# Attention over 32 images: exponentials times token-major input, then W_out W_v on the result

## The chip, the cores and the metric

The kernel runs on one core of one Trainium2 chip. The metric is device microseconds of that core for one whole call, median of several runs. Lower is better.

## The reference, cut to what matters

```
x: (32, 256, 32, 32) f32        # B, C, H, W; 1024 tokens per image, 256 channels
q, k, v = split(w_in @ x + b_in)              # 1x1 convolutions
scores  = einsum('bchw,bcHW->bhwHW', q, k) / sqrt(256)
h       = einsum(softmax(scores over HW), v)
out     = w_out @ h + b_out + x
```

All arithmetic is f32. Both kernels fold the weights first: the scores come from x^T A x with A = W_k^T W_q plus bias terms, and W_out W_v is one 256x256 matrix, so that q, k and v are never made one by one.

## The kernel before

Each f32 operand of TensorE is kept as two fp32r tiles, hi (rounded) and lo (the rest), and a product is three matmuls per 128 rows of contraction: lo*hi, hi*lo, hi*hi (`PASSES`). Five engines run in order of their own programs and meet at semaphores. Engines: PE is TensorE, ACT ScalarE, DVE VectorE, POOL GpSimd, SP the engine that issues most DMAs.

An image ("batch") has two halves of 512 queries, j = 0 and 1. TensorE's program for batch b (`batch`, at the end) is, with the number of matmuls:

- `scores(b, 0)`: 8 tiles (128 keys x 512 queries) of 6 matmuls, 48 in all
- `values(b-1, 1)`: 48 matmuls into the two banks `pv`, exponentials times v
- `scores(b, 1)`: 48 matmuls
- `values(b, 0)`: 48 matmuls
- `project(b+1)`: 12 tiles of 6 matmuls: 4 tiles of g = A x (512 columns wide) and 8 tiles of v (258 columns: 256 channels of W_out W_v x and two columns for the key bias)

Scores and projections share a ring of four PSUM banks. For each half ACT takes the score tiles out of PSUM into s (`take_scores`, L402), adding the key bias sk. DVE follows with a running maximum over key tiles (`max_step_of`, L489 and L493), then `maximum_everywhere` (transposes and small reductions, L498 to L518) and subtracts the maximum in four chunks (L570). ACT makes the exponentials (`exp_chunk`, L409) and their rounded copy e_hi (`round_p`, L416), and POOL makes e_lo (`split_p`, L289) and the sums of the exponentials (L301, L307). DVE turns the sums into reciprocals (`divide`) and multiplies the `pv` banks by them (`scale_output`, L597). POOL adds the residual (L313) and SP stores. Each projection tile is rounded by ACT (`round_proj`: g L388, v L393, sk L391) and its remainder is made by DVE (`split_proj`: g L584, v L588). `ACT_ORDER` and `DVE_ORDER` interleave these by hand with the exponentials of the second half; other orders serve batch 0.

The next batch's first scores need `proj_out`, that is the g tiles with both parts. The loops run over batches 1 to 30, two per iteration; batches 0 and 31 are written out, and the last half has a tail of its own (`values_tail`, `tail_sum_step`, `finish_tail`, `add_last`).

Of the kernel before, what the change touches and what calls it, by code (L numbers as in the profile page):

```python
# [24 lines left out]
F32 = mybir.dt.float32  # L25
F32R = mybir.dt.float32r
# [5 lines left out]
def attention_program(nc, x, w_in, b_in, w_out, b_out, out):  # L32
# [15 lines left out]
    VW = C + 2  # L48
    LINE = 512
    VROW = C + LINE // 4  # L50
# [4 lines left out]
    PROJ = GT + KT  # L55
    MAXES = KT - 1
    assert HALVES == 2 and B % 2 == 0 and SCORES % RING == 0 and PROJ % RING == 0


    PROJECTIONS = []  # L60
    for th in range(HALVES):
        PROJECTIONS += [("g", th, cb) for cb in range(CB)]
        PROJECTIONS += [("v", th, kt) for kt in range(KT // HALVES * th, KT // HALVES * (th + 1))]


    SCALES = 4
    DIVIDE = SCALES + CB

    ACT_ORDER = "E0 E1 R0 E2 R1 E3 P0 P1 P2 R2 P3 P4 P5 R3"
    DVE_ORDER = "M0 M1 M2 M3"

    ACT_ORDER_FIRST = "P0 E0 P1 P2 E1 P3 R0 P4 P5 P6 P7 E2 P8 R1 P9 E3 P10 P11 R2 R3"
    DVE_ORDER_FIRST = "M0 P0 M1 P1 P2 M2 P3 P4 P5 M3 P6 P7"

    assert CHUNKS == 4 and CB == 2 and PROJ >= 10

    PROJECTIONS_FIRST = [p for p in PROJECTIONS if p[0] == "g"] + [p for p in PROJECTIONS if p[0] == "v"]  # L80

    def order(text):
        steps = [(step[0], int(step[1:])) for step in text.split()]
        done = sum(kind == "P" for kind, _ in steps)
        return steps + [("P", t) for t in range(done, PROJ)]

    def proj_at(b, r):
        return (PROJ + SCORES) * b + r  # L90

    def score_at(b, j, kt):
        return (PROJ + SCORES) * b + PROJ + KT * j + kt

# [10 lines left out]
    b_out_v = b_out.rearrange("(t p) -> p t", p=P)  # L105

    with ExitStack() as ctx:
# [10 lines left out]
        win = sb("win", [P, 3 * CB, C])  # L118
        wout = sb("wout", [P, CB, C])
# [12 lines left out]
        wv = {p: sb(f"wv_{p}", [P, CB, VROW], F32R) for p in ("hi", "lo")}  # L132
# [10 lines left out]
        v = [{p: sb(f"v{i}_{p}", [P, KT, C], F32R) for p in ("hi", "lo")} for i in range(2)]  # L143
        sk = sb("sk", [P, KT])

        s = [sb(f"s{j}", [P, KT, QH]) for j in range(HALVES)]
        e = {p: sb(f"e_{p}", [P, KT, QH], F32R) for p in ("hi", "lo")}
# [27 lines left out]
        ones_ready = sem("ones_ready")  # L175
        x_loaded = [sem(f"x_loaded{th}") for th in range(HALVES)]
# [5 lines left out]
        wout_t_full = sem("wout_t_full")  # L182
        wout_t_ready = sem("wout_t_ready")
# [14 lines left out]
        ring_full = sem("ring_full")  # L198
        scores_out = sem("scores_out")
        proj_hi = sem("proj_hi")  # L200
        proj_out = sem("proj_out")
# [35 lines left out]
        def _(sp):  # L237
# [16 lines left out]
            load_half(0, 0)  # L254
            sp.dma_start(wout[:], w_out_v).then_inc(wout_loaded, 16)
            sp.dma_start(win[:, 2 * CB:, :].rearrange("p (n t) c -> p n t c", t=CB),
                         w_in_v[:, 2:]).then_inc(wv_loaded, 16)
            load_half(0, 1)
            sp.dma_start(bv_row[:], b_in[2 * C:3 * C].unsqueeze(0).broadcast_to([P, C])).then_inc(bv_loaded, 16)
            load(1)  # L260

            def batch(b):
                store(b - 1, 0)
                load(b + 1)
                store(b - 1, 1)
# [13 lines left out]
        def _(pool):  # L279
            def split_x(b, th):  # L280
                part = slice(th * QH, (th + 1) * QH)
                pool.wait_ge(x_hi, HALVES * b + th + 1)
                nc.gpsimd.tensor_tensor(xs["lo"][:, :, part], raw[:, :, part],  # L283
                                        xs["hi"][:, :, part].bitcast(F32), ALU.subtract).then_inc(x_lo, 1)

# [32 lines left out]
            for p in ("hi", "lo"):  # L318
                nc.gpsimd.memset(wv[p][:, :, C + 1:VW].bitcast(F32), 0.0).then_inc(consts_ready, 1)
# [3 lines left out]
            for th in range(HALVES):  # L323
                split_x(0, th)

            def batch(b, par, first=False, last=False):
                h = HALVES * b
                if not first:
                    add_residual(b - 1, 0, 1 - par)
                if first:  # L330
                    pool.wait_ge(e_lo, 1)
                for c in range(1 if first else 0, CHUNKS):
                    split_p(h, 0, c)
                if not first:
                    add_residual(b - 1, 1, 1 - par)
                    sum_chunk(h, 0, 1)
                if not last:
                    for th in range(HALVES):
                        split_x(b + 1, th)
                if first:  # L340
                    sum_chunk(h, 0, 1)
                for c in range(2, CHUNKS):
                    sum_chunk(h, 0, c)
                sum_pair(h)
# [23 lines left out]
        def _(act):  # L368
            def round_x(b, th):
# [3 lines left out]
                wait(act, ring_full, score_at(b - 1, th, KT - 1) + 1)  # L373
                nc.scalar.copy(xs["hi"][:, :, part], raw[:, :, part]).then_inc(x_hi, 1)  # L374

            def keep_residual(b, par):
# [3 lines left out]
                for cb in range(CB):  # L380
# [3 lines left out]
            def round_proj(b, par, t, tiles=PROJECTIONS):  # L384
                act.wait_ge(ring_full, proj_at(b, t) + 1)
                kind, th, i = tiles[t]
                if kind == "g":
                    nc.scalar.activation(g["hi"][:, i, th * QH:(th + 1) * QH], ring[t % RING][:], ACT.Identity,  # L388
                                         bias=gq[:, i:i + 1]).then_inc(proj_hi, 1)
                else:  # L390
                    nc.scalar.activation(sk[:, i:i + 1], ring[t % RING][:, C:C + 1], ACT.Identity,  # L391
                                         bias=cqk[:, 0:1]).then_inc(sk_ready, 1)
                    nc.scalar.copy(v[par]["hi"][:, i, :], ring[t % RING][:, 0:C]).then_inc(proj_hi, 1)  # L393

            def take_scores(b, j, kt):
                if kt == 0:
# [3 lines left out]
                    act.wait_ge(sk_ready, KT * (b + 1))  # L400
                act.wait_ge(ring_full, score_at(b, j, kt) + 1)
                nc.scalar.activation(s[j][:, kt, :], ring[kt % RING][:], ACT.Identity,  # L402
                                     bias=sk[:, kt:kt + 1]).then_inc(scores_out, 1)
# [28 lines left out]
            for t in range(PROJ):  # L432
                round_proj(0, 0, t, PROJECTIONS_FIRST)
            act.wait_ge(fb_ready, 1)
            keep_residual(0, 0)

            def batch(b, par, first=False, last=False):
                h = HALVES * b
                for kt in range(KT):
                    take_scores(b, 0, kt)  # L440

                early = RING if first else 0
                for kt in range(early):
                    take_scores(b, 1, kt)
# [6 lines left out]
                else:  # L451
                    exponentials(h, 0)
                for kt in range(early, KT):
                    take_scores(b, 1, kt)
                    if not first and kt < 2:
                        round_p(h, 0, CHUNKS - 2 + kt)
                if not last:
                    for th in range(HALVES):
                        round_x(b + 1, th)
                if last:  # L460
                    for c in range(CHUNKS):
                        exp_chunk(h + 1, 1, c)
                        round_p(h + 1, 1, c)
                else:
                    for kind, n in order(ACT_ORDER_FIRST if first else ACT_ORDER):
                        if kind == "E":
                            exp_chunk(h + 1, 1, n)
                        elif kind == "R":
                            round_p(h + 1, 1, n)
                        else:  # L470
                            round_proj(b + 1, 1 - par, n)
# [10 lines left out]
        def _(dve):  # L482
# [61 lines left out]
            def tail_invert(h, j):  # L544
                dve.wait_ge(den_full, j + 1)
                nc.vector.reciprocal(r[:], ring[2 + j][:, 0:QB]).then_inc(r_ready, 1)
# [32 lines left out]
            def split_proj(b, par, t, tiles=PROJECTIONS):  # L579
                dve.wait_ge(proj_hi, PROJ * b + t + 1)  # L580
                kind, th, i = tiles[t]
                if kind == "g":
                    part = slice(th * QH, (th + 1) * QH)
                    nc.vector.scalar_tensor_tensor(  # L584
                        out=g["lo"][:, i, part], in0=ring[t % RING][:], scalar=gq[:, i:i + 1],
                        in1=g["hi"][:, i, part].bitcast(F32), op0=ALU.add, op1=ALU.subtract).then_inc(proj_out, 1)
                else:
                    nc.vector.tensor_tensor(v[par]["lo"][:, i, :], ring[t % RING][:, 0:C],  # L588
                                            v[par]["hi"][:, i, :].bitcast(F32),
# [320 lines left out]
```

## Time and profile before

| | |
|---|---|
| median of 3 runs | 1772.15 us (1772.14 to 1772.81) |
| profiled execution, its own time | 1771.84 us |
| its span | 1770.0 us |
| PE busy | 1764.0 us, 100% |
| DVE, ACT, POOL busy | 1384.1 (78%), 1177.6 (67%), 1440.4 us (81%) |

The span runs from the first to the last instruction; 1.84 us lie around it. A row's start is in microseconds from the span's start. Matmuls are pipelined, so that one lasts 0.39 us on its row while the next starts 0.23 us after it. In merged rows ("x2") the length runs from the first start to the last end.

### The profile page before, as it was taken

The page shows a single profiled execution, that of the slowest core. Times are in us where ns is not written, and L with a number is a line of the kernel's source. Part 1 is how long each engine was busy: PE and PEld are TensorE (multiplying, and loading weights), DVE is VectorE, ACT ScalarE, POOL GpSimd, SP SyncE. Part 2 cuts the span into 40 slices and gives each one's busy share as a digit, 9 for nine tenths or more (in the row PEclk, how much of TensorE's full clock was granted, in tenths as well). Part 3 has the DMA queues.
Part 4 walks back from the last instruction along what each step waited for, and adds up shares of the span by engine and source line. Part 5 has one row for each costly group of instructions (what it writes and reads, how often), then busy time and mean ns, then how long its engine had stood idle before and what let it go on. Part 6 is the DMA issues. An engine that isn't in the chain of part 4 may idle for free.

```text
span 1770.0 us, 27870 instructions
## 1 busy us (share of the span) xinstructions
PE 1764.0 (100%) x8508; PEld 1490.9 (84%) x8508; DVE 1384.1 (78%) x2570; ACT 1177.6 (67%) x1793; POOL 1440.4 (81%) x645
## 2 busy tenths in 40 slices
PE   9999999999999999999999999999999999999998
PEld 8888888888888888888888888888888888888887
DVE  6877877778877778777787777877778877788778
ACT  5767666666666766767667667666676666666664
POOL 1998777987779877789777897777977779877787
PEclk9999999999999999999999999999999999999999
DMA  2011111011110011110111101101011110111100
GB/s 75 11 39 48 47 41 42 15 45 47 47 36 26 34 47 47 36 41 19 47 47 36 47 12 47 47 36 47 12 47 47 46 37 19 40 47 47 36 24 36
DMA packets 36353, 68.51 MB, mean 39 GB/s; under 512 B 2800, under 2 KB 3184, under 8 KB 36336
## 3 DMA queue, kind: packets, MB, share of 16 engines
q1 hardware_dynamic: 35520, 68.03, 11.1%
q10 hardware_dynamic: 816, 0.27, 0.1%
q8 instruction: 9, 0.15, 0.0%
q14 instruction: 8, 0.07, 0.0%
HBM read 34.74 MB, written 33.55 MB: 39 GB/s over the span
## 4 chain that ended last, share of the span: by engine, by line
PE 98%; POOL 1%; DVE 1%; issue 0%; ACT 0%; POOLq 0%; DVEq 0%
PE ring L732 59%; PE pv L806 38%; POOL e_lo L289 1%; POOL dsum L301 0%; PE ring L768 0%; PE pv L825 0%; PE pv L815 0%; POOL e_lo L294 0%; POOL o L313 0%; DVE s L570 0%; PE ring L851 0%; PE mb L815 0%; POOL dsum L307 0%; ACT e_hi L416 0%; PE ring L856 0%
## 5 line engine op out<-in xcount | busy, mean ns | idle before, releaser
L289 POOL TENSOR_TENSOR e_lo<-s,e_hi 128x1024 fp32r<-128x1024 f32 x254 | 603.7, 2411 | 297.1 <-ACT e_hi L416 297.1
L402 ACT ACTIVATE s<-ring,sk 128x512 f32<-128x512 f32 x512 | 352.6, 691 | 258.4 <-PE ring L732 256.9
L409 ACT ACTIVATE s<-s 128x1024 f32<-128x1024 f32 x256 | 271.2, 1059 | 254.5 <-DVE s L570 250.3
L806 PE MATMUL pv<-e_hi,v_lo 128*128 128x512 f32 x1008 | 392.2, 389 | 0.0
L806 PE MATMUL pv<-e_hi,v_hi 128*128 128x512 f32 x1008 | 392.1, 389 | 0.0
L806 PE MATMUL pv<-e_lo,v_hi 128*128 128x512 f32 x1008 | 392.1, 389 | 0.0
L493 DVE TENSOR_TENSOR mx<-mx,s 128x512 f32<-128x512 f32 x384 | 268.1, 698 | 111.4 <-ACT s L402 105.8
L732 PE MATMUL ring<-x_hi,g_lo 128*128 128x512 f32 x1024 | 315.7, 389 | 0.0
L732 PE MATMUL ring<-x_lo,g_hi 128*128 128x512 f32 x1024 | 315.5, 389 | 0.0
L732 PE MATMUL ring<-x_hi,g_hi 128*128 128x512 f32 x1024 | 315.3, 389 | 0.0
L301 POOL TENSOR_TENSOR dsum<-dsum,s 128x1024 f32<-128x1024 f32 x126 | 304.0, 2412 | 13.8
L570 DVE TENSOR_TENSOR s<-s,mb 128x1024 f32<-128x1024 f32 x256 | 295.7, 1216 | 2.2
L416 ACT CAST e_hi<-s 128x1024 fp32r<-128x1024 f32 x256 | 268.9, 1051 | 0.3
L732 PEld LDWEIGHTS ring<-x_lo,g_hi 128*128 128x128 f32 x1024 | 192.2, 188 | 40.3
L732 PEld LDWEIGHTS ring<-x_hi,g_hi 128*128 128x128 f32 x1024 | 192.2, 188 | 40.2
L806 PEld LDWEIGHTS pv<-e_hi,v_lo 128*128 128x128 f32 x1008 | 189.2, 188 | 39.5 <-POOL e_lo L289 0.2
L806 PEld LDWEIGHTS pv<-e_hi,v_hi 128*128 128x128 f32 x1008 | 189.2, 188 | 39.4
L806 PEld LDWEIGHTS pv<-e_lo,v_hi 128*128 128x128 f32 x1008 | 189.2, 188 | 39.2
L732 PEld LDWEIGHTS ring<-x_hi,g_lo 128*128 128x128 f32 x1024 | 190.1, 188 | 37.7
L584 DVE SCALAR_TENSOR_TENSOR g_lo<-ring,gq,g_hi 128x512 fp32r<-128x512 f32 x128 | 95.9, 751 | 160.2 <-ACT g_hi L388 160.2
L283 POOL TENSOR_TENSOR x_lo<-raw,x_hi 128x1024 fp32r<-128x1024 f32 x64 | 153.3, 2416 | 7.4 <-ACT x_hi L374 7.2
L301 POOL TENSOR_TENSOR dsum<-s 128x1024 f32<-128x1024 f32 x63 | 151.8, 2409 | 0.0
(96 smaller groups left out, 2361.9 us busy)
## 6 DMA issues: line engine op xcount, KB each, us to landing
raw<-in_x SPq DMA_DIRECT2D x64, 512.0 KB, 4.6
out<-o SPq DMA_DIRECT2D x63, 512.0 KB, 2.8
win<-in_L_conv_w_in SPq DMA_DIRECT2D x1, 512.0 KB, 3.7
wout<-in_L_conv_w_out SPq DMA_DIRECT2D x1, 256.0 KB, 6.3
win<-in_L_conv_w_in SPq DMA_DIRECT2D x1, 256.0 KB, 6.5
out<-o SPq DMA_DIRECT2D x1, 256.0 KB, 2.3
out<-o ACTq DMA_DIRECT2D x1, 256.0 KB, 2.7
bv_row<-in_L_conv_b_in SPq DMA_DIRECT2D x1, 128.0 KB, 6.9
```

The lines of the kernel that those rows point to most:

```text
L283: nc.gpsimd.tensor_tensor(xs["lo"][:, :, part], raw[:, :, part], xs["hi"][:, :, part].bitcast(F32), ALU.subtract).then_inc(x_lo, 1)
L289: nc.gpsimd.tensor_tensor(e["lo"][:, part, :], s[j][:, part, :], e["hi"][:, part, :].bitcast(F32), ALU.subtract).then_inc(e_lo, 1)
L301: nc.gpsimd.tensor_tensor(dsum2[:], a, s[j][:, CHUNK * c:CHUNK * (c + 1), :], ALU.add).then_inc(sum_step, 1)
L402: nc.scalar.activation(s[j][:, kt, :], ring[kt % RING][:], ACT.Identity, bias=sk[:, kt:kt + 1]).then_inc(scores_out, 1)
L409: nc.scalar.activation(s[j][:, part, :], s[j][:, part, :], ACT.Exp, scale=SCALE).then_inc(exp_done, 1)
L416: nc.scalar.copy(e["hi"][:, part, :], s[j][:, part, :]).then_inc(e_hi, 1)
L493: nc.vector.tensor_tensor(mx[:], mx[:], s[j][:, kt, :], ALU.max).then_inc(max_step, 1)
L570: nc.vector.tensor_tensor(part, part, mb[:].unsqueeze(1).broadcast_to([P, CHUNK, QH]), ALU.subtract).then_inc(sub_done, 1)
L584: nc.vector.scalar_tensor_tensor(out=g["lo"][:, i, part], in0=ring[t % RING][:], scalar=gq[:, i:i + 1], in1=g["hi"][:, i, part].bitcast(F3 ...
L732: last = nc.tensor.matmul(dst, stationary(a, cb), moving(m_, cb), start=(i == 0), stop=(i == len(steps) - 1))
L806: last = nc.tensor.matmul(pv[ob][:], v[par][a][:, kt, ob * P:(ob + 1) * P], e[m_][:, kt, :], start=(kt == 0 and i == 0), stop=(kt == KT - ...
```

## The change

The second factor of the attention product becomes x itself, token-major: a second copy of the input, `x_tok` (batch, token, channel), is handed to the kernel beside x, as is the transpose of W_out. Exponentials times x gives u (256 channels x 512 queries of each half), and W_out W_v is applied to u afterwards. So:

- `project` keeps the 4 g tiles and loses the 8 v tiles. `outputs(b, j)` is new: 2 tiles of 6 matmuls of 512 columns for each half, into ring banks, after the scores of the same half of the next batch.
- u is taken out of `pv` as hi by ACT (`round_u`) and lo by DVE (`split_u`), two of each for a half; `scale_output` now reads the ring bank of the output product.
- x_tok is loaded for each batch by SP (1 MB), rounded by ACT in two pieces (`round_tokens`), and POOL makes its lo part in two pieces (`split_tokens`).
- the key bias is no longer a column of the v product: DVE multiplies each 128x256 token tile by a row `u_row` with a running sum to one column (`key_bias_step`, 8 a batch, each waiting for the one before), and adds a constant (`key_bias`). They stand between the maximum steps of the second half.
- ACT's and DVE's written orders are gone: in every batch ACT makes all exponentials and rounded copies of the second half, then rounds the 4 g tiles, then u; DVE subtracts all four chunks and then splits g and u. `scale_output` moves behind `maximum_everywhere`.

The core of the diff, in the order SP, POOL, ACT, DVE, PE:

```diff
+            def load_tokens(b, home=tok):
+                sp.dma_start(home[:], x_tok_v[b]).then_inc(tok_loaded, 16)
             def batch(b):
                 store(b - 1, 0)
                 load(b + 1)
+                sp.wait_ge(xt_lo, HALVES * (b + 1))
+                load_tokens(b + 1)
                 store(b - 1, 1)
...
             def batch(b, par, first=False, last=False):
                 h = HALVES * b
+                split_tokens(b, par, tok_first if first else tok)
                 if not first:
                     add_residual(b - 1, 0, 1 - par)
...
+            def round_u(h, cb, banks=pv):
+                act.wait_ge(pv_done, CHUNKS * (h + 1))
+                wait(act, out_full, CB * h)
+                nc.scalar.copy(u["hi"][:, cb, :], banks[cb][:]).then_inc(u_hi, 1)
...
                 if not last:
                     for th in range(HALVES):
                         round_x(b + 1, th)
+                    for th in range(HALVES):
+                        round_tokens(b + 1, 1 - par, th)
+                for c in range(CHUNKS):
+                    exp_chunk(h + 1, 1, c)
+                    if c > 0:
+                        round_p(h + 1, 1, c - 1)
+                round_p(h + 1, 1, CHUNKS - 1)
+                if not last:
+                    for t in range(GT):
+                        round_g(b + 1, t)
+                for cb in range(CB):
+                    round_u(h, cb)
...
+            def key_bias_step(b, kt, home=tok):
+                dve.wait_ge(tok_loaded, 16 * (b + 1))
+                wait(dve, sk_step, KT * b + kt)
+                nc.vector.scalar_tensor_tensor(
+                    out=products[:], in0=home[:, kt, :], scalar=1.0, in1=u_row[:],
+                    op0=ALU.mult, op1=ALU.mult, accum_out=sk_sum[:, kt:kt + 1]).then_inc(sk_step, 1)
...
                 for kt in range(1, KT):
                     max_step_of(b, 1, kt)
+                    if not first and kt <= CB:
+                        split_u(h - 1, kt - 1)
+                    if not last and kt >= KT // 2:
+                        for n in range(2):
+                            key_bias_step(b + 1, 2 * (kt - KT // 2) + n)
+                if not last:
+                    key_bias(b + 1, 1 - par)
                 maximum_everywhere(h + 1)
+                if not first:
+                    for ob in range(CB):
+                        scale_output(b - 1, 1, ob)
+                for c in range(CHUNKS):
+                    subtract_max(h + 1, 1, c)
...
+                    for t in range(GT):
+                        split_g(b + 1, t)
+                    for cb in range(CB):
+                        split_u(h, cb)
...
             def scores(b, j, kt):
                 if j == 0 and kt < RING:
-                    pe.wait_ge(proj_out, PROJ * b + PROJ - RING + kt + 1)
+                    pe.wait_ge(g_out, GT * b + kt + 1)
+                    if kt < CB:
+                        pe.wait_ge(g_out, GT * b + CB)
...
             def batch(b, par, first=False, last=False):
                 for kt in range(KT):
                     scores(b, 0, kt)
                 if not first:
+                    outputs(b - 1, 0)
                     values(b - 1, 1, 1 - par)
                 for kt in range(KT):
                     scores(b, 1, kt)
+                if first:
+                    pe.wait_ge(wv_ready, CB)
+                else:
+                    outputs(b - 1, 1)
                 values(b, 0, par)
                 if not last:
-                    for t in range(PROJ):
-                        project(b + 1, 1 - par, t)
+                    for t in range(GT):
+                        project(b + 1, t)
```

In batch 0 the W_out W_v product stands among the first scores, and the token tiles and key bias of batch 0 come before them. In the tail, `outputs` of the last first half stands ahead of the last chunk of the last product, and `outputs_tail` follows it.

## Rows read from the trace of the kernel before

**Rows 1.** The page: span, busy time, share of the chain that ended last.
```profile
span 1770.0 us, 27870 instructions
...
PE 1764.0 (100%) x8508; PEld 1490.9 (84%) x8508; DVE 1384.1 (78%) x2570; ACT 1177.6 (67%) x1793; POOL 1440.4 (81%) x645
...
PE 98%; POOL 1%; DVE 1%; issue 0%; ACT 0%; POOLq 0%; DVEq 0%
```

**Rows 2.** Timeline of PE in one batch: start, length, line, tiles, count.
```profile
865.96 0.39 PE L806 MATMUL pv<-e_hi,v_lo 128*128 128x512 f32 x1
...
876.84 0.62 PE L732 MATMUL ring<-x_hi,at_lo 128*128 128x512 f32 x2
...
879.55 0.40 PE L732 MATMUL ring<-wv_hi,x_lo 128*128 128x258 f32 x2
...
882.43 0.63 PE L732 MATMUL ring<-x_hi,at_lo 128*128 128x512 f32 x2
```

**Rows 3.** Timeline of PE: first score matmul of batch 1 and of batch 31.
```profile
66.60 0.62 PE L732 MATMUL ring<-x_hi,g_lo 128*128 128x512 f32 x2
...
1709.45 0.63 PE L732 MATMUL ring<-x_hi,g_lo 128*128 128x512 f32 x2
```

**Rows 4.** Groups by line: POOL's split, and DVE's and ACT's work for the v tiles.
```profile
L283 POOL TENSOR_TENSOR x_lo<-raw,x_hi 128x1024 fp32r<-128x1024 f32 x64 | 153.3, 2416 | 7.4 <-ACT x_hi L374 7.2
...
L588 DVE TENSOR_TENSOR v_lo<-ring,v_hi 128x256 fp32r<-128x256 f32 x256 | 108.0, 422 | 52.9 <-ACT v_hi L393 52.8
...
L393 ACT CAST v_hi<-ring 128x256 fp32r<-128x256 f32 x256 | 97.0, 379 | 0.0
L584 DVE SCALAR_TENSOR_TENSOR g_lo<-ring,gq,g_hi 128x512 fp32r<-128x512 f32 x128 | 95.9, 751 | 160.2 <-ACT g_hi L388 160.2
...
L391 ACT ACTIVATE sk<-ring,cqk 128x1 f32<-128x1 f32 x256 | 70.0, 274 | 20.6 <-PE ring L732 19.0
```

**Rows 5.** Timeline of DVE after the second half's scores of one batch.
```profile
866.97 0.70 DVE L493 TENSOR_TENSOR mx<-mx,s 128x512 f32<-128x512 f32 x1 [0.66 <-ACT s L402]
867.70 0.72 DVE L498 STREAM_TRANSPOSE mx_t<-mx 128x512 f32<-128x512 f32 x1
...
871.56 4.62 DVE L570 TENSOR_TENSOR s<-s,mb 128x1024 f32<-128x1024 f32 x4
```

**Rows 6.** Timeline of DVE: two independent instructions, and two where the second waits.
```profile
858.51 1.29 DVE L597 TENSOR_TENSOR o<-pv,rb 128x512 f32<-128x512 f32 x2
...
861.03 1.43 DVE L493 TENSOR_TENSOR mx<-mx,s 128x512 f32<-128x512 f32 x2
```

**Rows 7.** Timeline of ACT: score copies, exponentials and rounded copies.
```profile
866.15 0.69 ACT L402 ACTIVATE s<-ring,sk 128x512 f32<-128x512 f32 x1 [0.67 <-PE ring L732]
...
872.82 2.19 ACT L409 ACTIVATE s<-s 128x1024 f32<-128x1024 f32 x2 [4.09 <-DVE s L570]
...
905.82 2.19 ACT L409 ACTIVATE s<-s 128x1024 f32<-128x1024 f32 x2 [3.90 <-DVE s L570]
...
911.71 0.67 ACT L402 ACTIVATE s<-ring,sk 128x512 f32<-128x512 f32 x1
912.28 1.04 ACT L416 CAST e_hi<-s 128x1024 fp32r<-128x1024 f32 x1
913.22 0.69 ACT L402 ACTIVATE s<-ring,sk 128x512 f32<-128x512 f32 x1
```

**Rows 8.** Timeline of ACT and DVE: the first two g tiles, back to back.
```profile
11.75 1.26 ACT L388 ACTIVATE g_hi<-ring,gq 128x512 fp32r<-128x512 f32 x2 [0.57 <-PE ring L856]
...
12.56 1.41 DVE L584 SCALAR_TENSOR_TENSOR g_lo<-ring,gq,g_hi 128x512 fp32r<-128x512 f32 x2 [2.58 <-ACT g_hi L388]
```

**Rows 9.** Timeline of DVE in batch 0: maximum steps 4 to 7, second half.
```profile
49.03 3.11 DVE L493 TENSOR_TENSOR mx<-mx,s 128x512 f32<-128x512 f32 x4 [1.57 <-ACT s L402]
```

**Rows 10.** Timeline of ACT's queue: the last DMA issued.
```profile
1766.86 0.37 ACTq L479 DMA_DIRECT2D out<-o  x1
```

**Rows 11.** DMA issues by line: count, KB each, median us to landing.
```profile
raw<-in_x SPq DMA_DIRECT2D x64, 512.0 KB, 4.6
```

More of the change, by code:

```diff
@@ L54, in attention_program, with score_slot, scores_of @@
     GT = HALVES * CB
-    PROJ = GT + KT
     MAXES = KT - 1
[L57 to L93, printed above, removed]
+    assert HALVES == 2 and B % 2 == 0 and CHUNKS == 4 and CB == 2 and RING == 4 and KT == 8
+    G_TILES = [(th, cb) for th in range(HALVES) for cb in range(CB)]
+    G_SLOT = (0, 1, 2, 3)
+    OUT_SLOT = ((0, 1), (2, 3))
+    def score_slot(j, kt):
+        return (CB * j + kt) % RING
+    def scores_of(b, j, kt):
+        return SCORES * b + KT * j + kt
     def wait(eng, sem, count):
@@ L333, in batch @@
                     split_p(h, 0, c)
+                if first:
+                    for th in range(HALVES):
+                        split_x(b + 1, th)
+                for c in range(1, CHUNKS):
+                    sum_chunk(h, 0, c)
+                sum_pair(h)
+                if not first and not last:
+                    for th in range(HALVES):
+                        split_x(b + 1, th)
                 if not first:
                     add_residual(b - 1, 1, 1 - par)
[L336 to L344, printed above, removed]
                 if last:
@@ L395, in take_scores, with round_tokens, round_g @@
-            def take_scores(b, j, kt):
+            def round_tokens(b, par, th, home=tok):
+                part = slice(th * KT // HALVES, (th + 1) * KT // HALVES)
+                act.wait_ge(tok_loaded, 16 * (b + 1))
+                wait(act, pv_done, CHUNKS * HALVES * (b - 1))
+                nc.scalar.copy(xt[par]["hi"][:, part, :], home[:, part, :]).then_inc(xt_hi, 1)
+            def round_g(b, t):
+                act.wait_ge(g_full, GT * b + t + 1)
+                th, i = G_TILES[t]
+                nc.scalar.activation(g["hi"][:, i, th * QH:(th + 1) * QH], ring[G_SLOT[t]][:], ACT.Identity,
+                                     bias=gq[:, i:i + 1]).then_inc(g_hi, 1)
@@ L459, in batch @@
                         round_x(b + 1, th)
-                if last:
[L461 to L471, printed above, removed]
+                    for th in range(HALVES):
+                        round_tokens(b + 1, 1 - par, th)
[9 more added lines that the diff above has]
+                    round_u(h, cb)
+                if last:
+                    for cb in range(CB):
+                        act.wait_ge(pv_tail, cb + 1)
+                        act.wait_ge(out_full, CB * (h + 1))
+                        nc.scalar.copy(u["hi"][:, cb, :], ring[cb][:]).then_inc(u_hi, 1)
             batch(0, 0, first=True)
@@ L577, in split_first @@
                                         ALU.subtract).then_inc(e_lo, 1)
[L579 to L589, printed above, removed]
-                                            ALU.subtract).then_inc(proj_out, 1)
@@ new lines, in outputs_tail, with step @@
+            def outputs_tail(h):
+                def step(ob, cb, a, m_, start=False, stop=False):
+                    return nc.tensor.matmul(pv[ob][:], wv[a][:, cb, ob * P:(ob + 1) * P], u[m_][:, cb, :],
+                                            start=start, stop=stop)
+                pe.wait_ge(u_lo, CB * h)
+                pe.wait_ge(u_hi, CB * h + 1)
+                for ob in range(CB):
+                    step(ob, 0, "lo", "hi", start=True)
+                    step(ob, 0, "hi", "hi")
+                pe.wait_ge(u_lo, CB * h + 1)
+                for ob in range(CB):
+                    step(ob, 0, "hi", "lo")
+                pe.wait_ge(u_hi, CB * h + 2)
+                for ob in range(CB):
+                    step(ob, 1, "lo", "hi")
+                    step(ob, 1, "hi", "hi")
+                    if ob == 0:
+                        pe.wait_ge(u_lo, CB * h + 2)
+                    step(ob, 1, "hi", "lo", stop=True).then_inc(out_full, 1)
@@ L871, in batch @@
                     scores(b, 0, kt)
+                    if first and kt == KT // 2:
+                        pe.wait_ge(wout_t_loaded, 16)
+                        pe.wait_ge(wv_loaded, 16)
+                        pe.wait_ge(u_row_ready, 1)
+                        for c in range(CB):
+                            full = weights(pv[c][:, 0:C], lambda t: wv_in(t, c), lambda t: wout_t[:, t, :])
+                        full.then_inc(wv_full, 1)
                 if not first:
+                    outputs(b - 1, 0)
                     values(b - 1, 1, 1 - par)
```

341 lines of the change are left out of this document (193 added, 148 removed).

## The prediction

> **What bounds the kernel now.** I read the page first: its chain that ended last is TensorE for 98% of 1770.0 us, and TensorE is busy for all but 6 us [rows 1]. A busy TensorE says little by itself, since its rows overlap; so I went to its timeline and looked at the distance from start to start. The 48 matmuls of a values block start 10.88 us before the next block (865.96 to 876.84), 0.2267 us each [rows 2]. The 24 matmuls of 258 columns in the first v group take 2.88 us (879.55 to 882.43), 0.120 us each [rows 2]. A batch before has 216 wide and 48 narrow ones: 216 x 0.2267 + 48 x 0.120 = 54.73 us. The first scores of batch 1 and of batch 31 lie 30 batches apart, (1709.45 - 66.60) / 30 = 54.76 us each [rows 3]. So TensorE never waits in the steady batches, and its matmul count is the time. POOL follows at 45 us a batch (1440.4 / 32), DVE at 43, ACT at 37 [rows 1].
>
> **What TensorE saves.** It loses 48 narrow matmuls a batch (5.76 us) and gains 24 wide ones (5.44 us): 240 x 0.2267 = 54.41 us, 0.35 us less than the measured batch. That is the floor, and 30 x 0.35 = 10.5 us over the steady batches is the whole prize.
>
> **What the other engines get.** POOL gains two splits of 2.42 us for the tokens: about 50 of 54.4 us [rows 1, 4]. I laid its work out against the batch: it still waits for e_hi at the start of the first half's exponentials for some 2 us, and its e_lo parts are ready more than 10 us before TensorE reads them, so it sets nothing. Were that cover gone, each microsecond would go on the batch. ACT loses 8 v copies and 8 sk copies (8 x (0.379 + 0.274) = 5.2 us [rows 4]) and gains two token copies of about 1.04 us and four u copies of about 0.69 us, as its copies of those sizes take [rows 7]: 4.8 us. DVE loses 8 x 0.422 = 3.4 us and gains four u splits of about 0.7 us and the key bias. None of the three becomes the bound by its sum. What matters is where the work stands.
>
> **The chain that closes the batch.** Before, the g tiles are rounded and split in between the exponentials of the second half. Afterwards ACT rounds the first g tile only when all exponentials and rounded copies of that half are done, and DVE splits behind that. The next batch's first score matmul needs two g tiles split. So a second path runs from the end of scores(b, 1) to the next scores, beside the 54.41 us of matmuls. Up to the end of those scores TensorE has done 156 wide matmuls, 48 + 12 + 48 + 48: 35.36 us after the batch's first score. From there (times from the end of the second half's scores):
>
> 1. Before, the last maximum step starts at 1.01 (866.97 against 865.96), the transpose at 1.74 and the first subtraction at 5.60 (871.56) [rows 2, 5].
> 2. Eight key bias steps now stand among maximum steps 4 to 7. Call the distance from one such step to the next, which waits for it, K. Independent instructions of 0.69 us on DVE start 0.60 us apart, dependent ones of 0.70 us 0.73 us apart [rows 6]; so one round of a maximum step and two bias steps lasts 0.60 + K + (K - 0.13). ACT's score copies come every 1.36 us (6 x 0.2267), the last at 0.19 [rows 2, 7], so step 4 can start at about -3.05, the u splits fitting in the rounds before it. Step 7 starts at -3.05 + 3 x (0.47 + 2K), and the transpose 0.60 + 2K + 0.08 (the small key_bias) behind it: at -0.96 + 8K.
> 3. K is not in the trace: no row has a 128x256 multiply from two SBUF tiles with a running sum. From below: the v split of the same 128x256 size takes 0.422, with 0.03 of hand-over 0.45 [rows 4, 6]. From above: a scalar-tensor-tensor of twice the width takes 0.751, so 0.78 [rows 4]. I take 0.53: the lower row's 0.42, the 0.03, and 0.08 for bringing out the sum, nearer the low end since the work is half as wide as the upper row's. The transpose then starts at 3.28, 1.54 later than before.
> 4. Two scale_outputs now stand between the maximum and the subtraction: two starts of 0.60 less 0.12 of the hand-over they cover [rows 6]: 1.09. First subtraction at 5.60 + 1.54 + 1.09 = 8.23.
> 5. The first exponential starts 1.26 later (871.56 to 872.82 [rows 5, 7]).
> 6. In the other half ACT already runs four exponentials with two rounded copies among them in this order, 5.89 us (905.82 to 911.71), and a rounded copy takes its turn in 0.94 (912.28 to 913.22) [rows 7]. Two more copies: first g copy at 5.89 + 1.90 = 7.79.
> 7. Two g copies and two splits overlap: second copy 0.57 after the first, 0.69 long, then 0.10 for the hand-over and the split in front, and 0.75 for its split: 2.11 [rows 8]. About 0.15 to TensorE, an estimate; together with step 6, 9.90 + 0.15.
>
> Sum: 35.36 + 8.23 + 1.26 + 10.05 = 54.90 us. In general the batch is 50.66 + 8K, or 54.41 if that is more: TensorE waits before the first scores of each batch from K = 0.47 on, and at 0.53 it waits 0.49 us. The gain is eaten: 54.90 - 54.76 = +0.14 a batch, 30 x 0.14 = +4.2 us.
>
> The other new waits I cost at nothing. Score tiles 2 and 3 of the second half wait for scale_output of the first, due 24.5 + 2.7 us into the batch and done at about 17.7; outputs wait for u, split some 4 us before they are due; the g tiles wait for x_lo, done about 5 us early. Behind each of these TensorE would hold everything else, so if one were late its lateness would be added to the batch.
>
> A rule of the Trainium skill speaks against the key bias step. "Vector Engine (DVE) Microarchitecture Reference", section "Points that are easy to get wrong", says that a scalar-tensor-tensor instruction with two SBUF sources that are not bf16 runs at half rate, as no read port is left for the accumulator. No run here shows such an instruction; by the rule K would lie near the upper bound, and the batch near 57 us.
>
> **Ends.** Batch 0: TensorE no longer makes 8 v tiles ahead of the first scores (5.8 us), but batch 0's key bias (8 x 0.53 us on DVE) stands before the third g tile, and W_out W_v moves among the scores; I take the second half's maximum step 4 as 4 us earlier than 49.03 [rows 9], so 45.0. From step 4 the same path runs without scale_output: 3 x 1.53 + 0.60 + 1.06 + 0.08 + 3.86 + 1.26 + 10.05 = 21.5, so batch 1 starts at about 66.5 against 66.60 [rows 3]. TensorE, done with the g tiles about 16.3 us after the second half's scores, idles there for some 10 us; its granted clock, full in every slice before, may fall: 0 to 2.7 us (two score tiles at half rate); I take 1.
>
> Tail: from batch 31's first score to the last DMA issue is 57.41 us before (1709.45 to 1766.86 [rows 3, 10]). Afterwards 48.96 us of matmuls to the end of values(31, 0) (216 x 0.2267), 36 more to the third chunk (8.2), 12 for the outputs of half 0 (2.7), 6 (1.4), about 1.0 for the last sums on DVE, which scales half 0 first, 0.2, 6 (1.4), 12 outputs (2.7), then 1.7 for scaling and adding: 68.3. That is +10.9.
>
> Sum on the span: -0.1 + 1 + 10.9 + 4.2 = +16.0, 1786.0 us; with the 1.84 us around it, and the median 0.31 above the profiled time, 1788 us.
>
> **Rivals.** Differences under 0.2% (3.5 us) can't be told from none.
> - Forecast, 0.54: the chain closes the batch. K from 0.48 to 0.62: 54.50 to 55.62 us a batch, 1776 to 1810.
> - TensorE stays the bound, 0.22. K is 0.47 or less, or my hand-overs are too long by half a microsecond. For it: the sums of steps 4 and 7 are rough, and the margin is 0.49 us. Then 30 x -0.35 = -10.5 and +11.8 at the ends: 1773, the same. It decides as soon as the chain is under 19.05 us from the end of the scores.
> - Faster, 0.12: matmul count decides at the ends as well, since the next g tiles of batch 0 come out before TensorE runs dry, within 16.3 us of the scores instead of 26. Then all 1536 narrow matmuls (184.3 us) give way to 768 wide ones (174.1): 1762. Against it: ACT takes the last four score tiles of batch 0 only behind the first half's exponentials [rows 9].
> - The key bias costs what the double-width row costs, 0.06: K = 0.78, 56.9 us a batch, 1848. For it: the sum over a row is extra work; against it: only half as many elements pass. The half-rate rule named above, of the Trainium skill's "Vector Engine (DVE) Microarchitecture Reference", would end here.
> - Tokens come late, 0.06. SP issues the token load behind a store and two loads, at about 22 us of the batch; a load of half a megabyte lands in 4.6 us [rows 11], so three of that rate in a row land at 28 to 34, and the first bias step wants them at 32.9. Two microseconds late would be 30 x 2 more: about 1848.
>
> **Numbers.** Likeliest 1788. Its own range is 1776 to 1810. For 8 in 10 I go from 1767, which takes in the unmoved case and part of the faster one, to 1820 (K = 0.65, 55.86 us a batch). Faster 0.12, same 0.22, slower 0.66.
>
> **What would show it.** Right: first scores of neighbouring batches 54.9 us apart; a wait of TensorE's weight load of about half a microsecond on DVE's g_lo once a batch; the second half's first subtraction 8.2 us after its scores; a hole of 10 us in TensorE before batch 1. Wrong: 54.4 apart with no such wait (K small), over 56 (K large), or DVE waiting for the token DMA. POOL as the releaser of TensorE would break the argument itself.

## The result and the profile after

The median is 2177.71 us (four runs, 2177.47 to 2177.99) against 1772.14 for the kernel before on the same chip: a ratio of 1.2288 [1.2267, 1.2309], so 23% slower. The forecast was 1788, with 1767 to 1820 as its wide range. Slower was right; the size was not. The profiled span is 2176.0 us, 406.0 more than before [rows 1]. The page, in the order of [rows 1]: busy times, the granted clock by slices, then the chain that ended last by engine.

```profile
span 2176.0 us, 27258 instructions
...
PE 1842.7 (85%) x7732; PEld 1498.6 (69%) x7732; DVE 1775.1 (82%) x2987; ACT 1173.0 (54%) x1473; POOL 1601.0 (74%) x706
...
PEclk9799999999999999999999999999999999999999
...
PE 51%; DVE 21%; issue 20%; ACT 7%; DVEq 1%; ACTq 1%; POOL 0%; POOLq 0%
```

TensorE's share of the chain fell from 98% to 51%. The waits of PE (us in total, times, longest) tell what it waits for. Its timeline tells where: the first scores of batch 1 and of batch 31, as in [rows 3], and of one batch from the middle.

```profile
PE ring L789 <- DVE g_lo L612: 282.4, 32, 20.9
...
PE ring L789 <- DVE o L639: 44.7, 30, 1.5
```

```profile
80.75 1.22 PE L789 MATMUL ring<-x_hi,g_lo 128*128 128x512 f32 x2 [20.88 <-DVE g_lo L612]
...
1024.13 1.22 PE L789 MATMUL ring<-x_hi,g_lo 128*128 128x512 f32 x2 [8.62 <-DVE g_lo L612]
...
1029.22 0.63 PE L789 MATMUL ring<-x_hi,g_lo 128*128 128x512 f32 x2
...
1079.84 0.73 PE L789 MATMUL ring<-x_hi,at_lo 128*128 128x512 f32 x2 [1.49 <-DVE o L639]
...
1091.48 1.22 PE L789 MATMUL ring<-x_hi,g_lo 128*128 128x512 f32 x2 [8.61 <-DVE g_lo L612]
...
2102.87 1.19 PE L789 MATMUL ring<-x_hi,g_lo 128*128 128x512 f32 x2 [8.72 <-DVE g_lo L612]
```

So the place is the forecast's: once a batch, ahead of the first scores, on the split of the g tiles. But the wait is 8.6 us and not 0.49. A second wait, which the forecast did not name, stands at 1079.84: the third g tile waits 1.49 us until `scale_output` has read its ring bank. It adds nothing to the batch, since ScalarE rounds the first g tile only at 1089.30. The books of the 406 us, with [rows 3] and [rows 10]: the first score of batch 1 comes at 80.75 instead of 66.60, +14.15; the next 30 batches take (2102.87 - 80.75) / 30 = 67.40 instead of 54.76, +379.27; from batch 31's first score to the last DMA issue it is 70.25 instead of 57.41, +12.84. Together +406.26. The last DMA issue:

```profile
2173.12 0.37 ACTq L508 DMA_DIRECT2D out<-o  x1
```

Why TensorE waits shows in the groups by line (busy us, mean ns of one, idle before):

```profile
L620 DVE SCALAR_TENSOR_TENSOR products<-tok,u_row 128x256 f32<-128x256 f32 x248 | 431.2, 1739 | 4.5
...
L620 DVE SCALAR_TENSOR_TENSOR products<-s,u_row 128x256 f32<-128x256 f32 x8 | 3.4, 424 | 0.7
...
L285 POOL TENSOR_TENSOR x_lo<-raw,x_hi 128x1024 fp32r<-128x1024 f32 x63 | 161.8, 2589 | 8.1 <-DVE x_lo L666 8.0
```

The same instruction, a key bias step, takes 424 ns in the eight steps for batch 0, during which POOL stands idle (its row of 17.66 below waits for them), and 1739 ns on average in the 248 steps for the later batches. The forecast took 0.42. DVE does not wait for a semaphore there (4.5 us of idle time for all 248): it is busy, and slow. The timelines of DVE and of POOL side by side say when.

```profile
1058.80 0.70 DVE L522 TENSOR_TENSOR mx<-mx,s 128x512 f32<-128x512 f32 x1 [0.49 <-ACT s L417]
1059.41 2.60 DVE L620 SCALAR_TENSOR_TENSOR products<-tok,u_row 128x256 f32<-128x256 f32 x1
1061.94 0.07 DVE L620 DVE_READ_ACCUMULATOR products<-tok,u_row 128x1 f32 x1
1062.05 2.51 DVE L620 SCALAR_TENSOR_TENSOR products<-tok,u_row 128x256 f32<-128x256 f32 x1
...
1074.19 0.41 DVE L620 SCALAR_TENSOR_TENSOR products<-tok,u_row 128x256 f32<-128x256 f32 x1
...
1074.64 0.43 DVE L620 SCALAR_TENSOR_TENSOR products<-tok,u_row 128x256 f32<-128x256 f32 x1
...
1075.25 0.71 DVE L527 STREAM_TRANSPOSE mx_t<-mx 128x512 f32<-128x512 f32 x1
...
1080.30 4.60 DVE L599 TENSOR_TENSOR s<-s,mb 128x1024 f32<-128x1024 f32 x4
```

```profile
17.66 4.67 POOL L293 TENSOR_TENSOR xt_lo<-s,xt_hi 128x1024 fp32r<-128x1024 f32 x2 [5.66 <-DVE products L620]
...
1059.33 2.40 POOL L311 TENSOR_TENSOR dsum<-s 128x1024 f32<-128x1024 f32 x1
1061.88 4.95 POOL L311 TENSOR_TENSOR dsum<-dsum,s 128x1024 f32<-128x1024 f32 x2
1066.91 1.35 POOL L317 TENSOR_TENSOR dsum<-dsum 128x512 f32<-128x512 f32 x1
1068.21 5.16 POOL L285 TENSOR_TENSOR x_lo<-raw,x_hi 128x1024 fp32r<-128x1024 f32 x2
1080.46 2.41 POOL L323 TENSOR_TENSOR o<-o,res 128x1024 f32<-128x1024 f32 x1 [7.09 <-DVE o L639]
```

The step that starts at 1059.41 ends at 1062.01, 0.28 behind the end of POOL's instruction of 1059.33; the step of 1062.05 ends at 1064.56, about where the first of POOL's next two must end. POOL is idle from 1073.4 to 1080.46, and the last two steps, at 1074.19 and 1074.64, take 0.41 and 0.43. The maximum steps between, which have one source in PSUM (mx), keep their 0.70 throughout. The whole trace says the same. Of the 256 steps, 69 meet no POOL instruction, and they take 0.40 to 0.43. The other 187 take 0.87 to 2.62, and each of them ends 0.28 to 0.29 behind the end of a POOL instruction that it overlaps. So the theory: **a DVE instruction with two SBUF sources stands still while a GpSimd tensor instruction runs**, and its recorded length holds the wait. The Trainium skill, "SBUF — State Buffer", section "Who interferes with whom", says that a VectorE instruction with two SBUF inputs contends with a GpSimd instruction that reads SBUF, and calls the pair of ports that the two share an exclusive lock. The rows above agree, 0.41 against 2.60.

The wait has a second cost. Busy time of PE with its matmuls, of PEld, DVE, ACT and POOL, then granted clock and DMA, in three stretches around one wait:

```profile
1015.50:1024.00 8.50, 0.01 (x1) 0.00 (x0) 3.38 (x5) 8.50 (x11) 6.63 (x4) 0.69 0.16 62
1024.00:1029.00 5.00, 4.87 (x12) 3.82 (x13) 3.20 (x6) 2.01 (x4) 5.00 (x3) 0.50 0.02 5
1029.00:1078.00 49.00, 49.00 (x218) 40.53 (x216) 43.99 (x79) 24.85 (x31) 36.41 (x17) 1.00 0.16 54
```

After 8.5 us without a matmul TensorE starts at a granted clock of 0.50, the 1.2 GHz level, and keeps it for 12 matmuls: 5.09 us from 1024.13 to 1029.22 instead of 12 x 0.2267 = 2.72, so 2.37 lost in each batch.

Put into the forecast's formula: the second half's scores end at 1061.88 (ScalarE's last score copy, at 1062.07, less the 0.19 of step 2), so the transpose is 13.37 later, where step 2 had -0.96 + 8K. K is 1.79 in this batch, not 0.53. Then 50.66 + 8 x 1.79 + 2.37 = 67.35, and 67.40 was measured.

### The profile page after: what moved, and what is told of

Same layout as the page of the kernel before. It is cut to its first block, busy times and chain, and to the rows that moved or that the text cites. A ratio compares the mean times of both kernels' runs of the same rounds, so it can differ in the third digit from the quotient of the medians.

```text
span 2176.0 us, 27258 instructions
## 1 busy us (share of the span) xinstructions
PE 1842.7 (85%) x7732; PEld 1498.6 (69%) x7732; DVE 1775.1 (82%) x2987; ACT 1173.0 (54%) x1473; POOL 1601.0 (74%) x706
## 4 chain that ended last, share of the span: by engine, by line
PE 51%; DVE 21%; issue 20%; ACT 7%; DVEq 1%; ACTq 1%; POOL 0%; POOLq 0%
PE ring L789 34%; PE pv L904 16%; DVE products L620 11%; DVE s L599 3%; ACT s L424 3%; ACT e_hi L431 2%; DVE g_lo L612 1%; DVE m L541 1%; DVE mx_t L527 1%; DVE mb L529 1%; DVE o L639 1%; ACT s L417 1%; ACT g_hi L402 1%; DVE mb L538 1%; DVE mx L522 1%
## 5 line engine op out<-in xcount | busy, mean ns | idle before, releaser
L789 PE MATMUL ring<-x_hi,g_lo 128*128 128x512 f32 x1024 | 351.6, 427 | 282.4 <-DVE g_lo L612 282.4
L620 DVE SCALAR_TENSOR_TENSOR products<-tok,u_row 128x256 f32<-128x256 f32 x248 | 431.2, 1739 | 4.5
L323 POOL TENSOR_TENSOR o<-o,res 128x1024 f32<-128x1024 f32 x63 | 151.8, 2410 | 345.0 <-DVE o L639 345.0
L904 PE MATMUL pv<-e_hi,xt_lo 128*128 128x512 f32 x1008 | 392.2, 389 | 0.0
L904 PE MATMUL pv<-e_hi,xt_hi 128*128 128x512 f32 x1008 | 392.1, 389 | 0.0
L904 PE MATMUL pv<-e_lo,xt_hi 128*128 128x512 f32 x1008 | 392.1, 389 | 0.0
L789 PE MATMUL ring<-x_lo,g_hi 128*128 128x512 f32 x1024 | 339.9, 415 | 0.0
L904 PEld LDWEIGHTS pv<-e_hi,xt_lo 128*128 128x128 f32 x1008 | 189.2, 188 | 39.5 <-POOL e_lo L299 0.2
L904 PEld LDWEIGHTS pv<-e_hi,xt_hi 128*128 128x128 f32 x1008 | 189.2, 188 | 39.3
L904 PEld LDWEIGHTS pv<-e_lo,xt_hi 128*128 128x128 f32 x1008 | 189.2, 188 | 39.2
```

Source lines behind the costliest of these rows:

```text
L323: nc.gpsimd.tensor_tensor(o[j][:], o[j][:], res[par][:, :, j * QH:(j + 1) * QH], ALU.add).then_inc(o_ready, 1)
L620: nc.vector.scalar_tensor_tensor(out=products[:], in0=home[:, kt, :], scalar=1.0, in1=u_row[:], op0=ALU.mult, op1=ALU.mult, accum_out=sk_s ...
L789: last = nc.tensor.matmul(dst, stationary(a, cb), moving(m_, cb), start=(i == 0), stop=(i == len(steps) - 1))
L904: last = nc.tensor.matmul(pv[ob][:], xt[par][a][:, kt, ob * P:(ob + 1) * P], e[m_][:, kt, :], start=(kt == 0 and i == 0), stop=(kt == KT - ...
```

## The experiments

Two theories stood against the blocking by GpSimd: that the running sum makes the instruction slow, and that the second half's new order on ScalarE costs the time. The runs take the parts apart. Their edits are cut to the lines that matter. Ratios are to the kernel before on the same chip.

**1. The row in PSUM.** ScalarE copies `u_row` into a free part of the bank of `mb`; the key bias steps read it there. The steps and their places stay.

```diff
+row_ps = mb[:, QUADS * QB:QUADS * QB + C]
+nc.scalar.copy(row_ps, u_row[:]).then_inc(row_copied, 1)   # ScalarE, among the second half's scores
-out=products[:], in0=home[:, kt, :], scalar=1.0, in1=u_row[:],
+out=products[:], in0=home[:, kt, :], scalar=1.0, in1=row_ps,
```

> The changed kernel, with the row that the tokens are multiplied by copied by ScalarE into a free part of a PSUM bank once a batch, so that each of VectorE's key bias steps reads one SBUF and one PSUM tile, as nearly all of its other steps do; same steps, same places, same sums. Theory A (a VectorE instruction with two SBUF sources waits for the tensor instruction that GpSimd is running): the step falls from 1.74 us on average to the 0.42 that it takes while GpSimd is idle, 0.45 from step to step; the chain after the second half's scores falls under the matmuls, the batch is 54.4 us, TensorE does not fall to its lower clock, and the time is 1770 to 1780. Rival B (multiplying with a running sum is slow by itself): no change, 2150 to 2180. Rival C (reading the token tile beside ScalarE's copies and the DMA is what is slow): no change either, for the token tile is still read from SBUF.

Measured: 1880.75 us, 1.0608 [1.0591, 1.0626]. The groups by line give the step, and DVE's timeline and then POOL's what was left over.

```profile
L628 DVE SCALAR_TENSOR_TENSOR products<-tok,mb 128x256 f32<-128x256 f32 x248 | 103.1, 416 | 4.7
```

```profile
1040.90 2.33 DVE L634 TENSOR_SCALAR sk<-sk_sum,cqk 128x8 f32<-128x8 f32 x1
```

```profile
1038.24 4.96 POOL L313 TENSOR_TENSOR dsum<-dsum,s 128x1024 f32<-128x1024 f32 x2
```

The step fell from 1739 to 416 ns by the move of one source, beside the same GpSimd work: all 248 overlap a POOL instruction, and none takes more than 0.42. The time missed the expectation by some 100 us, since the wait moved (run 5 tests this): `key_bias`, eight numbers wide with one SBUF source and an SBUF result, took 0.23 us in the changed kernel where GpSimd was idle (1075.11 there) and takes 2.33 here, ending at 1043.23 where POOL's pair ends (1043.20). An instruction of one source can be blocked as well. The same section of "SBUF — State Buffer" in the Trainium skill names the tensor-scalar form as one that can enter a mode of two ports and then contends with GpSimd; the 2.33 agrees.

**2. No key bias steps after batch 0.** This leaves out the key bias of batches 1 to 31 (batch 0's serves for all) and keeps the new orders of ACT and DVE. POOL's and ACT's waits for the steps go with them.

```diff
-pool.wait_ge(sk_step, KT * (b + 1))
+pool.wait_ge(sk_step, KT)
-act.wait_ge(sk_ready, b + 1)
+act.wait_ge(sk_ready, 1)
-                        for n in range(2):
-                            key_bias_step(b + 1, 2 * (kt - KT // 2) + n)
-                if not last:
-                    key_bias(b + 1, 1 - par)
-                                     bias=sk[par][:, kt:kt + 1])
+                                     bias=sk[0][:, kt:kt + 1])
```

> The changed kernel without the key bias steps of batches 1 to 31: their scores take the key bias of batch 0 (left out: the right bias of these batches). It tells what the rest of the change costs. Theory: with the steps gone the chain from the second half's scores to the next g tiles is about 18.0 us, under the 19.05 that the matmuls leave, so the batch is 54.4 us and the ends cost what they were priced at: 1768 to 1778. Rival: the order in which ScalarE rounds g behind all exponentials costs by itself, the batch stays over 55 us and the time over 1790.

Measured: 1772.31 us, 1.0001 [0.9992, 1.0011]. TensorE's first scores of batches 1 and 31, and the last DMA issue:

```profile
64.96 1.22 PE L784 MATMUL ring<-x_hi,g_lo 128*128 128x512 f32 x2 [6.41 <-DVE g_lo L612]
...
1699.65 0.62 PE L784 MATMUL ring<-x_hi,g_lo 128*128 128x512 f32 x2
```

```profile
1767.22 0.37 ACTq L508 DMA_DIRECT2D out<-o  x1
```

A batch is (1699.65 - 64.96) / 30 = 54.49 us, the floor of 54.41 within 0.08; the tail is 67.57, +10.16. So everything of the change but the key bias comes out even with the kernel before, and ScalarE's order by itself costs nothing in the steady batches.

**3. The multiply without its sum.** It leaves out the sum over the row, and with it the right key bias.

```diff
-nc.vector.scalar_tensor_tensor(out=products[:], in0=home[:, kt, :], scalar=1.0, in1=u_row[:],
-    op0=ALU.mult, op1=ALU.mult, accum_out=sk_sum[:, kt:kt + 1])
+nc.vector.tensor_tensor(products[:], home[:, kt, :], u_row[:], ALU.mult)
```

> The changed kernel with the steps of batches 1 to 31 as plain multiplies of the same two SBUF tiles, without the sum (left out: the right key bias of these batches, which comes from batch 0's sums). Theory A (two SBUF sources against GpSimd): nothing changes, about 1.7 us a step and 2140 to 2180 us. Rival B (the running sum is slow): 0.4 us a step and 1770 to 1790.

Measured: 2175.29 us, 1.2274 [1.2249, 1.2298].

```profile
L628 DVE TENSOR_TENSOR products<-tok,u_row 128x256 f32<-128x256 f32 x248 | 432.9, 1745 | 4.6
```

A plain multiply takes 1745 ns, with the sum it was 1739. Again 187 of the 248 overlap a POOL instruction, and the 61 that do not take 0.41 to 0.43. The running sum is not the cause.

**4. The kernel before, with its maximum in SBUF.** Nothing of the change is in it. Each maximum step then has two SBUF sources.

```diff
+mxs = sb("mxs", [P, QH])
-nc.vector.tensor_tensor(mx[:], mx[:], s[j][:, kt, :], ALU.max)
+nc.vector.tensor_tensor(mxs[:], mxs[:], s[j][:, kt, :], ALU.max)   # reduction and transpose alike
```

> The kernel before, with its running maximum kept in an SBUF tile and not in the PSUM bank: VectorE's maximum steps then read two SBUF tiles; nothing else changes. Theory A: each such step waits for the GpSimd instruction that is running, up to 2.4 us, its mean goes from 0.70 to 1.5 us or more, and the time rises by 100 to 500 us. Rivals B and C: the same time within a few us, for no sum and no token tile is involved.

Measured: 2126.02 us, 1.1996 [1.1972, 1.202].

```profile
L494 DVE TENSOR_TENSOR mxs<-mxs,s 128x512 f32<-128x512 f32 x384 | 681.1, 1774 | 15.1 <-ACT s L403 3.0
```

```profile
PE ring L733 <- DVE g_lo L585: 268.4, 32, 8.9
```

A maximum step goes from 0.70 [rows 5] to 1.77 us on average, and the kernel before becomes 20% slower with TensorE waiting at the same place. The blocking belongs to the operands and not to the new work.

**5. The row in PSUM, and the constant added by ScalarE.** The edit of run 1, and besides no blocked DVE instruction left on the path.

```diff
+act.wait_ge(sk_step, KT * (b + 1))                # ScalarE, behind round_tokens
+nc.scalar.activation(sk[par][:], sk_sum[:], ACT.Identity, bias=cqk[:, 0:1])
-key_bias(b + 1, 1 - par)                          # DVE
```

> The kernel with the row in PSUM, and besides the constant is added to the eight sums by ScalarE, ahead of the second half's exponentials, and no longer by VectorE in the chain: in the run with the row in PSUM that one small VectorE instruction (SBUF to SBUF, one source) lasted 2.33 us while GpSimd ran. Theory A, widened (also a one-source SBUF-to-SBUF instruction can wait for GpSimd): with both gone the bias steps and nothing else lie in the chain, at 0.46 us each; the batch is 54.3 to 54.8 us, TensorE's clock stays full but for the first batches, and the time is 1770 to 1785. Rival: the remaining 6% of the run with the row in PSUM are the order of ScalarE and the scaling in the chain, and 1850 to 1880 stays.

Measured: 1786.66 us, 1.0083 [1.0068, 1.0099], span 1784.7, granted clock 0.998. TensorE's timeline at the first scores of batch 1, of one in the middle and of batch 31, and two neighbouring steps of DVE:

```profile
68.13 1.22 PE L801 MATMUL ring<-x_hi,g_lo 128*128 128x512 f32 x2 [9.27 <-DVE g_lo L625]
...
1001.35 0.73 PE L801 MATMUL ring<-x_hi,g_lo 128*128 128x512 f32 x2 [0.54 <-DVE g_lo L625]
...
1714.13 0.62 PE L801 MATMUL ring<-x_hi,g_lo 128*128 128x512 f32 x2
```

```profile
1034.39 0.41 DVE L634 SCALAR_TENSOR_TENSOR products<-tok,mb 128x256 f32<-128x256 f32 x1
...
1034.85 0.42 DVE L634 SCALAR_TENSOR_TENSOR products<-tok,mb 128x256 f32<-128x256 f32 x1
```

The row in PSUM alone had left 1880.75, so the small `key_bias` was most of what was left of the loss. The time is a little above the expected 1785. This is nearly the kernel that the forecast priced, with the constant on ScalarE: (1714.13 - 68.13) / 30 = 54.87 us a batch where it had 54.90, and 1786.66 where it had 1788. K is 0.46. How much of that agreement is chance stands below.

**6. The same, with the steps behind the subtractions.** The steps leave the chain that closes the batch: they follow the four subtractions of the second half, with the row in the bank of `mx`, which is free by then; ScalarE rounds two g tiles ahead of the last rounded copy, and in batch 0 between the exponentials, where DVE splits them among its subtractions.

```diff
-key_bias_step(b + 1, 2 * (kt - KT // 2) + n)      # DVE, between maximum steps 4 to 7
+nc.scalar.copy(mx[:, 0:C], u_row[:])              # ScalarE, once the maximum is turned
+for kt in range(KT):                              # DVE, after subtract_max x 4
+    key_bias_step(b + 1, kt, row=mx[:, 0:C])
+# ScalarE, constant (B) as in run 5: "E0 E1 R0 E2 R1 E3 R2 G0 G1 R3 B0 G2 G3", first batch "E0 G0 G1 E1 G2 G3 R0 E2 R1 E3 R2 R3 B0"
```

> The best version that the experiments point to: the row in the free maximum bank in PSUM, the eight bias steps behind the second half's subtractions, where VectorE waits for ScalarE anyway, the constant on ScalarE, and the g tiles rounded among the last exponentials as in the kernel before, in batch 0 ahead of most of them. Theory: nothing is left in the chain, the batch is the matmuls' 54.41 us, the hole in TensorE before batch 1 shrinks from 10 us to about 4, and the time is 1762 to 1772, at or a little under the kernel before. Rival: the splits of g wait behind the bias steps, and the time is over 1775.

Measured: 1769.55 us (11 runs, 1768.75 to 1770.08), 0.9984 [0.9975, 0.9993].

```profile
59.39 0.62 PE L809 MATMUL ring<-x_hi,g_lo 128*128 128x512 f32 x2
...
68.87 1.05 PE L809 MATMUL ring<-x_hi,g_lo 128*128 128x512 f32 x2 [3.80 <-ACT s L423]
...
1697.17 0.62 PE L809 MATMUL ring<-x_hi,g_lo 128*128 128x512 f32 x2
```

TensorE bounds the steady batches again. Batch 1 starts 7.21 us earlier than before [rows 3], the 30 batches gain 5.07 in spite of a hole of 3.80 within batch 1, and the tail gives back 10.16. It is far ahead of the changed kernel, and 0.16% ahead of the one before. The interval lies just under 1, but the difference is less than the 0.2% below which the prediction counts two times as equal.

**7. Run 6 with the operands in SBUF.** The same late places, but the row in SBUF and the constant on DVE.

```diff
-key_bias_step(b + 1, kt, row=mx[:, 0:C])
+key_bias_step(b + 1, kt)                          # in1 = u_row in SBUF
+key_bias(b + 1, 1 - par)                          # DVE
```

> The same places, but with the row in SBUF and the constant on VectorE as in the changed kernel. Theory A: the steps meet GpSimd's split of the second half there, last 1.5 to 2.4 us each and delay the split of g behind them; the time is 2000 to 2200, so it is the operands and not the place that cost. Rival: the place in the chain is the cost, and this runs within 1% of the version with the row in PSUM.

Measured: 2267.24 us, 1.2793 [1.2769, 1.2816].

```profile
L622 DVE SCALAR_TENSOR_TENSOR products<-tok,u_row 128x256 f32<-128x256 f32 x248 | 603.1, 2432 | 8.0
```

Each step takes 2432 ns on average, about one POOL instruction [rows 4], as POOL works through its queue beside them; the time is above the expected 2000 to 2200. `key_bias` itself takes 0.42 on average here. So at the same place, where the row lies makes nearly all of the difference between 1769.55 and 2267.24.

**8. The changed kernel with the hole filled.** Thirty-six matmuls whose product is not used run on TensorE once the second half's maximum is turned, in the time in which it would wait.

```diff
+pe.wait_ge(mx_turned, HALVES * b + 2)
+for n in range(36):
+    nc.tensor.matmul(mx[:], at["hi"][:, 0, 0:P], xs["hi"][:, 0, 0:QH], start=True, stop=True)
```

> The changed kernel, with 36 more matmuls of 512 columns between the g tiles and the next scores of each batch, written to a free bank and read by nobody: they fill 8.2 of the 8.6 us for which TensorE waits there. They do no work that is wanted. Theory: the wait stays what it is, but the granted clock stays at 1.00, and the first twelve score matmuls of each batch start 0.227 instead of 0.426 us apart: 2.4 us a batch, 2095 to 2115 in all. Rival: the clock is no part of the loss, and the time stays at 2170 to 2180 or rises.

Measured: 2103.88 us (two runs, 2101.17 and 2106.59), 1.1871 [1.1849, 1.1893], granted clock 0.995 instead of 0.929. More matmuls, and 73.8 us less than the changed kernel; 31 batches of 2.37 are 73.5. That is the clock's share of the 406 us. What is left, some 332, is the wait and the ends, less the 0.35 a batch that TensorE saves; 10.16 of it, the tail, is there without the key bias too (run 2).

## Why the prediction was wrong

**What bounds the kernel and what TensorE saves** (54.41 a batch): right. Run 2 shows 54.49 with the key bias gone.

**The place and the path:** right. The chain after the second half's scores closes the batch, on the split of the g tiles, by 50.66 + 8K.

**Step 3, the size of K: the step that failed.** It was bounded by 0.45 and 0.78, taken as 0.53, and was 1.79 in the batch above. Both bounding rows, the v split and the g split [rows 4], read one source from the PSUM ring, so neither can show what a second SBUF source meets beside a busy GpSimd. The bound from above was a bound on width only. By itself the low end was the right one: 0.45 from start to start with GpSimd idle (1074.19 to 1074.64), 0.46 with the row in PSUM (run 5). The 0.08 for bringing out the sum, which no row of before gave, does not come on top. With two SBUF sources and the sum the step takes 424 ns with GpSimd idle, with one in PSUM 416, and the plain multiply of run 3 takes 0.41 to 0.43 where it meets no POOL instruction. So the half-rate rule of the Trainium skill's "Vector Engine (DVE) Microarchitecture Reference", "Points that are easy to get wrong", is not borne out by these rows.

**"What the other engines get": POOL "sets nothing".** POOL's sum was right (1601.0 / 32 = 50.0 us a batch, about 50 forecast), and POOL is not TensorE's releaser in any row that matters, which the forecast had named as the sign that would break it. The argument broke all the same, as POOL acts through the length of DVE's instructions. That DVE "gains" steps was priced in work and not in what runs beside them.

**The ends.** The tail was +10.9 forecast; 10.16 in runs 2, 5 and 6, and 12.84 with the half clock in the changed kernel. Batch 1's start was -0.1 + 1; -1.64 in run 2 and +1.53 in run 5, and +14.15 in the changed kernel, where the eight blocked steps stand in front.

**The clock** was priced once, for the hole before batch 1 (0 to 2.7, taken as 1). The size of one fall, 2.37 us, lies within that, but with a wait of 8.6 us it comes in every batch: 73.8 us by run 8.

**The chain's other terms, without the blocking** (run 5, the batch that ends at 1001.35): scores end at 981.61, transpose 3.49 later (step 2 gives 2.64 at K = 0.46, without the 0.08 of the small key_bias), first subtraction 5.06 behind it (4.95), exponential 1.24 after that (1.26), first g copy 7.78 later (7.79), then 2.17 to the first matmul (2.26). Steps 4 to 7 hold to 0.1 us or so. The transpose is late since maximum step 4 starts at -2.16 and not at -3.05; in the next batch, whose scores end at 1036.85, it starts at -3.07 and TensorE does not wait. So TensorE waits 0.5 to 0.8 us in every second batch, where the forecast had 0.49 in each. That the mean agrees to 0.03 us is in part chance: K is smaller than taken, and the formula with 0.46 gives 54.34, under the floor.

**The rivals.** TensorE stays the bound: not in the changed kernel; runs 2 and 6 are what it looks like. Faster: run 6 comes nearest. Tokens late: no; the load lands in 8.0 us (median) and is issued at 1048.88 for the step of 1059.41. K of the double width: K was larger still, for another reason.

The cause can be called shown: putting one source in PSUM cures it (runs 1, 5, 6), putting one in SBUF makes it, in the kernel before too (runs 4, 7), and the sum and the order do neither (runs 3, 2). No run takes GpSimd's work away; that the steps wait for GpSimd rests on the timelines, where every slow step ends just behind a POOL instruction and no step that meets none is slow.

## What to carry to other kernels

Before a new DVE instruction is priced, look where its sources and its result lie and what GpSimd does at that moment: two SBUF sources beside a busy GpSimd cost about one GpSimd instruction each where they meet one (2.4 us here), at 256 columns (run 7) and at 512 (run 4) alike. Bound its cost with rows that have the same operand places, and where none has, take GpSimd's instruction length as the upper end (the longest step, 2.62, is that and 0.2 more); moving one source to PSUM is a cheap cure (1739 to 416 ns). A wait of TensorE that recurs is to be priced with the clock that follows it, in every batch.

## What was not expected of the hardware

An eight-column instruction with one SBUF source and an SBUF result, `key_bias`, took 2.33 us beside GpSimd and 0.23 without. The blocked time stands in the trace as busy time of DVE and not as a wait, so that the waits named the g split and the chain gave POOL 0%. GpSimd pays less: its split of x went from 2416 [rows 4] to 2589 ns, and to 2849 in run 4.
